# Attention of a ViT layer on one core: value products issued two blocks at a time at every second step, and the gate's sigmoid computed as a tanh

### What does this kernel compute?

```
gate   = jax.nn.sigmoid(to_heads(x @ W_gate.T + b_gate))
scores = jnp.einsum('bhid,bhjd->bhij', q, k) * D ** (-0.5)      # 1024 x 1024 for each head
attn   = jax.nn.softmax(scores, axis=-1)
out    = jnp.einsum('bhij,bhid->bhjd', attn, v) * gate          # summed over the query index i
return x + out @ W_final.T + b_final
```

### What does the change do?

The blocks of one tile were issued at steps 4i+5, 4i+6, 4i+7 and 4i+8. Now two go out at step 4i+5 and two at 4i+7. The gate is stored as tanh(z/2); the values are stored with a factor of 0.5; and the end multiplies the weighed values by (tanh + 1), since sigmoid(z) = 0.5 (1 + tanh(z/2)). The additions on GpSimd and the reciprocals on VectorE are gone, with the waits on them, and the semaphore `g_exp` is named `g_tanh`.

```diff
-        INVERT_AT = {k: (0, q) for q, k in enumerate((11, 14, 17, 18, 21, 23, 26, 29))}
-        INVERT_AT.update({G_STEPS + k: (1, q) for q, k in enumerate((10, 11, 13, 15, 17, 19, 22, 25))})
         WEIGH_AT = {k: [(i, j) for i in range(15) if i != 7 for j in range(4)
-                        if k == min(4 * i + 5 + j, (i // TILES + 1) * G_STEPS - 1)] for k in range(STEPS)}
+                        if k == min(4 * i + 5 + j // 2 * 2, (i // TILES + 1) * G_STEPS - 1)] for k in range(STEPS)}
...
-            def add_one(b, c):
-                for j in (2 * c, 2 * c + 1):
-                    piece = gate[:, j // 2, (j % 2) * HALF:(j % 2 + 1) * HALF]
-                    hold(pool, "g_exp", b * 4 + j + 1)
-                    nc.gpsimd.tensor_scalar(piece, piece, 1.0, None, ALU.add).then_inc(S["g_one"], 1)
...
-                actv(gate[:, c, hf * HALF:(hf + 1) * HALF], spare(hf), ACT.Exp,
-                     bias=nbgate[:, c:c + 1], scale=-1.0).then_inc(S["g_exp"], 1)
+                actv(gate[:, c, hf * HALF:(hf + 1) * HALF], spare(hf), ACT.Tanh,
+                     bias=hbgate[:, c:c + 1], scale=0.5).then_inc(S["g_tanh"], 1)
...
-                    actv(v[:, 2 * j:2 * j + 2, :].rearrange("p t d -> p (t d)"), spare(j), ACT.Identity
-                         ).then_inc(S["v_read"], 1)
+                    actv(v[:, 2 * j:2 * j + 2, :].rearrange("p t d -> p (t d)"), spare(j), ACT.Identity,
+                         scale=0.5).then_inc(S["v_read"], 1)
...
-            V.tensor_scalar(nbgate[:], bgate, -1.0, None, ALU.mult).then_inc(S["setup"], 1)
+            V.tensor_scalar(hbgate[:], bgate, 0.5, None, ALU.mult).then_inc(S["setup"], 1)
...
-            def invert(b, c, q):
-
-                if q % 4 == 0:
-                    wait(dve, "g_one", b * 4 + 2 * c + q // 4 + 1)
-                piece = gate[:, c, q * P:(q + 1) * P]
-                V.reciprocal(piece, piece).then_inc(S["g_ready"], 1)
-
             def gated(b, g):
                 wait(dve, "pv_mm", b * 16 + 8 * (g + 1))
-                wait(dve, "g_ready", b * 16 + 8 * (g + 1))
+                wait(dve, "g_tanh", b * 4 + 2 * (g + 1))
                 for j in range(2):
                     piece = gate[:, g, j * 512:(j + 1) * 512]
-                    V.tensor_tensor(piece, ps[:, O_BANK + j, :], piece, ALU.mult).then_inc(S["og_ready"], 1)
+                    V.scalar_tensor_tensor(piece, piece, 1.0, ps[:, O_BANK + j, :], ALU.add, ALU.mult
+                                           ).then_inc(S["og_ready"], 1)
```

More of the change, by code:

```diff
@@ L96, in vit_layer_kernel @@
         gamma, beta, bgate = vecs[:, 0, :], vecs[:, 1, :], vecs[:, 2, :]
-        nbgate = tensor(sa, "nbgate", [P, DC])
+        hbgate = tensor(sa, "hbgate", [P, DC])
         bfin = tensor(sa, "bfin", [P, D])
@@ L175, in vit_layer_kernel @@
                      "a_ready n_ready xn_ready tr_mm tr_read h_sum ha_ready qk_mm qk_hi qk_lo v_mm v_read "
-                     "g_mm g_exp g_one g_ready stack0 stack1 score_mm max_done exp_done rinv_done vs_ready "
+                     "g_mm g_tanh stack0 stack1 score_mm max_done exp_done rinv_done vs_ready "
                      "pv_mm og_ready fin_mm fin_h h_out xt_mm xt_high xt_read ff_mm ff_act lg_mm lt_ready "
@@ L372, in image @@
                     root(3, b - 1)
-                add_one(b, 0)
                 if before:
@@ L377, in image @@
                     front(b + 1, 1 - par)
-                add_one(b, 1)
             over_images(pool, image)
@@ L531, in final @@
                     elif isinstance(b, int) and b == IMAGES - 1:
-                        wait(pe, "g_exp", b * 4 + 3 + j)
+                        wait(pe, "g_tanh", b * 4 + 3 + j)
                     else:
@@ L667, in image @@
                         if j < 2 and c == 0:
-                            wait(pe, "g_exp", b * 4 + 1 + j)
+                            wait(pe, "g_tanh", b * 4 + 1 + j)
                         project(b, 1, j, c)
@@ L681, in image @@
                         if TURN_AT[k] < 2:
-                            wait(pe, "g_exp", b * 4 + 3 + TURN_AT[k])
+                            wait(pe, "g_tanh", b * 4 + 3 + TURN_AT[k])
                         turn(b + 1, TURN_AT[k])
@@ L796, in high, with gated_tanh @@
                      scale=(SCALE if w == 0 else 1.0)).then_inc(S["qk_hi"], 1)
-            def gated_exp(b, c, hf):
+            def gated_tanh(b, c, hf):
                 wait(act, "g_mm", b * 4 + 2 * c + hf + 1)
-                actv(gate[:, c, hf * HALF:(hf + 1) * HALF], spare(hf), ACT.Exp,
-                     bias=nbgate[:, c:c + 1], scale=-1.0).then_inc(S["g_exp"], 1)
+                actv(gate[:, c, hf * HALF:(hf + 1) * HALF], spare(hf), ACT.Tanh,
+                     bias=hbgate[:, c:c + 1], scale=0.5).then_inc(S["g_tanh"], 1)
             def stage_hidden(b, u):
@@ L840, in image @@
                 for hf in range(2):
-                    gated_exp(b, 0, hf)
+                    gated_tanh(b, 0, hf)
                 for k in range(STEPS):
@@ L857, in image @@
                     if k in GATE_AT and GATE_AT[k][1] == 1:
-                        gated_exp(b, 1, GATE_AT[k][0])
+                        gated_tanh(b, 1, GATE_AT[k][0])
                     if k in QK1_AT and QK1_AT[k][1] == 1:
@@ L1055, in image @@
                         norm_3(b - 1, 1 - par, NORM_AT[k])
-                    if k in INVERT_AT:
-                        invert(b, *INVERT_AT[k])
                     if k in LOW1_AT:
```

### What does the profiler show before the change?

One profiled execution on the slowest core, in us unless ns is written; L12 is line 12 of the kernel. 1 busy time (PEld: TensorE's weight loads), 2 busy tenths in 40 slices (PEclk: granted clock), 3 DMA queues, 4 the chain that ended last, 5 costly groups with the idle time before them and its releaser, 6 DMA issues.

```text
span 1984.7 us, 32992 instructions
## 1 busy us (share of the span) xinstructions
PE 1777.5 (90%) x11396; PEld 1145.5 (58%) x11396; DVE 1257.3 (63%) x2027; ACT 1015.4 (51%) x1692; POOL 357.5 (18%) x271
## 2 busy tenths in 40 slices
PE   8587999999998999999989999999898734899998
PEld 4444455645654564556455645655362523899998
DVE  0357868587856866685858577766828269444443
ACT  1144755674575557556845675575667250222222
POOL 0200210201020111102010301020000052455554
PEclk9788899999999999999999999999799877899999
DMA  3133032403323141315042313412050160566663
GB/s 112 36 91 96 1 101 61 137 17 102 95 88 77 58 117 49 101 49 149 1 105 75 121 39 88 109 65 65 22 149 1 43 210 24 181 204 205 203 199 136
DMA packets 68114, 187.61 MB, mean 95 GB/s; under 512 B 14173, under 2 KB 14829, under 8 KB 67824
## 3 DMA queue, kind: packets, MB, share of 16 engines
q1 hardware_dynamic: 51952, 121.48, 21.6%
q0 software_dynamic: 16000, 63.98, 9.9%
HBM read 84.72 MB, written 51.38 MB: 69 GB/s over the span
## 4 chain that ended last, share of the span: by engine, by line
PE 71%; DVE 16%; issue 8%; ACT 2%; DMA 1%; SPq 1%; POOL 0%; DVEq 0%; ACTq 0%; POOLq 0%
PE ps L487 12%; PE ps L748 10%; PE ps L501 10%; PE ps L454 8%; DVE nmax L1045 6%; PE ps L558 3%; PE ps L736 3%; PE ps L559 3%; PE ps L560 3%; PE ps L475 3%; PE ps L537 3%; PE ps L515 3%; PE ps L586 2%; DVE oh L1102 2%; DVE bst L909 2%
## 5 line engine op out<-in xcount | busy, mean ns | idle before, releaser
L1045 DVE TENSOR_REDUCE nmax<-ps 128x1 f32<-128x1024 f32 x512 | 621.2, 1214 | 245.3 <-PE ps L487 240.0
L852 ACT ACTIVATE pr<-ps,nmax 128x1024 f32<-128x1024 f32 x512 | 570.4, 1114 | 329.4 <-DVE nmax L1045 272.8
L487 PE MATMUL ps<-stk,stq 96*128 96x512 f32 x1024 | 392.9, 466 | 66.0 <-ACT pr L852 38.5
L487 PEld LDWEIGHTS ps<-stk,stq 96*128 96x128 f32 x1024 | 159.4, 192 | 302.1 <-ACT pr L852 166.0
L501 PE MATMUL ps<-pr,vs 128*32 128x256 f32 x4096 | 320.0, 396 | 8.3 <-DVE vs L958 8.3
L748 PE MATMUL ps<-wd,hg 128*128 x1728 | 225.8, 287 | 0.0
L748 PEld LDWEIGHTS ps<-wd,hg 128*128 128x128 f32 x1728 | 213.0, 193 | 0.0
L501 PEld LDWEIGHTS ps<-pr,vs 128*32 128x32 f32 x4096 | 88.2, 109 | 206.8 <-issue 158.8
L889 ACT ACTIVATE hg<-ps 128x512 fp32r<-128x512 f32 x144 | 78.6, 597 | 250.7 <-PE ps L736 250.7
L341 POOL TENSOR_SCALAR vare<-mv 128x8 f32<-128x8 f32 x24 | 5.7, 238 | 1102.1 <-DVE mv L913 1102.1
L454 PE MATMUL ps<-wp,xt 128*128 128x256 f32 x768 | 196.9, 382 | 3.5 <-DVE qk L946 1.4
(11 more groups left out here) (125 smaller groups left out, 2059.3 us busy)
## 6 DMA issues: line engine op xcount, KB each, us to landing
token_rows<-staged SPq DMA_DIRECT2D x128, 256.0 KB, 2.0
xt<-x_in SPq DMA_DIRECT2D x64, 384.0 KB, 3.1
stq<-qk SPq DMA_DIRECT2D x192, 128.0 KB, 2.5
stk<-qk SPq DMA_DIRECT2D x192, 128.0 KB, 2.5
token_rows<-hres POOLq DMA_DIRECT2D x8, 1024.0 KB, 5.2
wd_raw<-w_down SPq DMA_DIRECT2D x16, 512.0 KB, 3.6
rows<-token_rows,slot_from POOLq DMA_INDIRECT x72, 4.7
out<-rows,slot_to POOLq DMA_INDIRECT x72, 2.6
```

The lines of the kernel that those rows point to most:

```text
L487: last = mm(ps[:, 2 * (k % SR) + j, :], stq[:, hh, i * P:(i + 1) * P], stk[:, hh, j * 512:(j + 1) * 512], start=True, stop=True)
L852: actv(pr[:, k % PR, :], ps[:, 2 * (k % SR):2 * (k % SR) + 2, :].rearrange("p a n -> p (a n)"), ACT.Exp, bias=nmax[:, k % 16:k % 16 + 1], ...
L1045: V.reduce_max(nmax[:, k % 16:k % 16 + 1], ps[:, 2 * (k % SR):2 * (k % SR) + 2, :].rearrange("p a n -> p (a n)"), AX_X, negate=True).then_ ...
```

### How long did it take before?

| | before |
|---|---|
| time, median of 3 runs | 1990.52 us (1990.08 to 1991.93) |
| the profiled execution: its own time | 1986.4 us |
| its span in the trace | 1984.7 us |
| TensorE busy | 1777.5 us (90%) |
| VectorE busy | 1257.3 us (63%) |
| ScalarE busy | 1015.4 us (51%) |
| GpSimd busy | 357.5 us (18%) |
| chain that ended last | TensorE 71%, VectorE 16%, issue 8%, ScalarE 2% |

### What did the forecast say?

TensorE was taken to bound the embedding steps, and the loop of score, maximum and exponential group 1. Gains of 11, 20 and about 3 us sum to 34 us, giving 1956 us, between 1938 and 1976.

### Did it help?

The kernel now needs 1.8% less time.

The kernel after takes 1954.0 us (median, 1951.85 to 1956.63), the kernel before 1990.3 us beside it: a ratio of 0.9821 with an interval of 0.9802 to 0.9841, about 36 us or 1.8% less. The profiled execution has a span of 1952.8 us.

The account below looks back on a forecast made before the run.

Parts of the forecast that it names:

- the embedding steps: Steps 8 to 31, all images but the last: pairs of weigh blocks save about 0.14 us each, 11 us over seven images.
- group 1: Steps 32 to 63: removing reciprocals from the chain, with the pairs, wins 2.5 us an image, 20 us over eight images.
- no new wait: Embedding steps: steps of 2.5 and 1.5 us together still exceed the path through maximum and exponential, so no wait is added.
- the one that let pairs only save in group 1: Steps 32 to 63: pairs were counted with the 7.5 us of possible savings, with no cost given for them.
- the one that took 2.5 of the reciprocals' 7.5 us an image as won: Steps 32 to 63: of 7.5 us only 2.5 us count, because the loop of score, maximum and exponential then binds.
- The last image: First half of the last image, which has no embedding: a gain of about 3 us.
- The reciprocals beside the embedding: Embedding steps: removing the reciprocals there gains nothing, being hidden behind TensorE; no separate size given.
- the additions on GpSimd: Gate additions on GpSimd: off the path, so no gain was counted for their removal.
- the changed final product: Final product at the end: stays of the same size, so no term in the sum.
- The strongest way to the other side: ScalarE: tanh needs its own table, six loads an image add 62 us, time about 2005 us; slower overall got 0.07.

### Why the prediction came out right, and which of its terms did not

The time was forecast as 1956 us and measured as 1954.0. That the sum held so closely is luck: the embedding steps gave 18.5 us more than forecast, steps 0 to 8 another 6.5 us that had no term, and group 1 gave nothing where 20 us were forecast.

**The main cause.** TensorE pays about 0.33 us for each trip from its full-width matmuls into the 32-column blocks of the weighing (the values' product with the exponentials) and back, and issuing the blocks in pairs makes about half as many of these trips. A block alone takes 0.57 us and two in a row 1.00, which is 0.14 us for the way in. The score behind a block takes 0.66 us and behind an embedding matmul 0.47, which is 0.19 us for the way back. Where TensorE is busy without a gap, in the embedding steps (8 to 31 of an image's 64, in which it also embeds the next image), this goes straight into the time: two steps went from 4.20 to 3.87 us. With the paired issue alone and the old gate the kernel took 1956.0 us against 1987.2, so that this half of the change carries nearly all of the gain. With the two blocks at the same steps but parted by one embedding matmul, the two steps took 4.20 us again and the embedding steps lost 26.5 of the 29.5 us that they had won; so it is the adjacency, and not that the blocks went out earlier, that gives nearly all of it. The other 3.0 us fit the one block an image that now goes out at step 7 and so ahead of these steps, by an estimate of 0.43 to 0.57 us in each of seven images; no run tests this.

**The embedding steps: right mechanism, term mis-sized.** The prediction took 0.14 us a pair and 11 us in all; measured were 0.33 us a pair and 29.5 us in all (336.3 to 306.8 us over seven images). It expected no new wait there, and TensorE did stay busy for all of the 43.82 us of image 3's steps. It counted the way into the blocks, which two lines of the trace showed side by side, and took the score's 0.66 us as fixed, which stood behind a block in nearly every embedding step before. The trace of the kernel before did hold the hints: the weight load of a score behind a block began only at the block's end, after 0.41 us of idle time, and in group 1 a score behind a full-width projection took 0.47 us (at 762.76 us). The pairs also shortened steps 0 to 8 by 6.5 us, for which the sum had no term.

**Group 1: wrong.** The prediction gave 20 us to the removal of the gate's reciprocals on VectorE and to the pairs in steps 32 to 63 (group 1, the second four heads). Measured over steps 36 to 60, the change gave nothing there: 353.3 us before and 354.0 after. The two halves of the change work against each other in it. With the tanh alone the stage fell to 346.4 us, so the new gate is worth 6.9 us there, against 20 us by the reciprocals' share of the chain (4.5% of the 55 us from 755 to 810 us in image 3, some 2.5 us an image). With the pairs alone it rose to 359.4 us, of which 3.2 us fall to the last image at a lower granted clock and 0.4 us to each of the others. With the tanh, and pairs only in the first half of each image, it was 346.5 us, and the whole kernel took 1939.6 us against 1987.2 before, less than with the full change. Two steps failed: the one that let pairs only save in group 1, and the one that took 2.5 of the reciprocals' 7.5 us an image as won (measured: 0.87). In group 1 the loop of score, maximum and exponential is nearly as long as TensorE's work; a pair of 1.00 us between two scores delays the second of them, its maximum and its exponential, and later scores wait for the exponentials. In image 3's group 1, with the tanh in both, TensorE waited 3.0 us for exponentials with pairs and 0.7 us without; it was busy for 41.36 and 43.25 us, while the stage took 45.25 and 44.25 us. Over images 0 to 6, all at a granted clock of 1.00, pairs cost 6.2 us there with the tanh and 2.8 us with the old gate.

**The last image: the term cannot be read from these times.** It has no embedding, and 3 us were expected in its first half. Steps 8 to 31 gave 1.3 us with the full change and 5.4 us with the tanh alone, but TensorE's granted clock differs there: it was 0.77 before (43.7 us), 0.84 after (42.4 us) and 1.00 with the tanh alone (38.3 us). With the same code in these steps, three kernels with tanh and pairs took 42.4, 40.2 and 39.0 us at 0.84, 0.96 and 1.00. In the kernel before, four of the steps took 8.65 us at 0.50 (1.2 GHz), with TensorE busy throughout, and four 6.57 us at 1.00 (2.4 GHz). Whether the change moves the clock there is not shown. In the last image's steps 36 to 60, at 1.00 in both, the tanh alone gave 41.7 - 40.1 = 1.7 us; at 1.00 in its steps 8 to 31, with the tanh, pairs cost 0.7 us (39.0 against 38.3 us).

**The reciprocals beside the embedding: right.** The prediction called them hidden behind TensorE. With the tanh gate alone VectorE was busy for 33.28 us and not 40.14 in image 3's embedding steps, and the stage took 47.94 us in both. Nor did the additions on GpSimd or the changed final product matter (682 ns before, 685 after).

**The table loads: right.** The strongest way to the other side was that tanh needs a table load of its own. The traces before and after have the same 17 loads, 15 of them at the gelu and the exponential, and none at the tanh. The Trainium skill, in "ScalarE: Activation LUTs" (Table sets), lists tanh in the exponential's set; the trace agrees. The 2005 us given for this rival do not follow from its terms: half of 62 us on top of 1956 is 1987 us.

In sum, of the 33.8 us that the trace shows up to the last exponential, the embedding steps gave 29.5, steps 0 to 8 gave 6.5, the last image's first half 1.3, group 1 took 0.7, and the rest 2.9 us. Of these last, 2.2 us stand in two gaps between images (behind images 2 and 4), where the granted clock was 0.87 and 0.85 after and 0.93 before.

### What carries over to other kernels?

Where TensorE alternates between full-width matmuls and blocks on 32 columns, read both ends of the trip: the first matmul of the block and the first one behind it, and whether weight loads sit idle until the block ends. Grouping blocks pays where TensorE has no gap, and can cost where a loop through other engines is about as long as TensorE's work; decide it for each stage. A piece's share of the chain need not be what its removal gives: here the removal gave about a third of it (0.87 of some 2.5 us an image).

### What did the runs show of the hardware?

In these traces the weights of a full-width matmul are loaded under a full-width matmul that still runs, but hardly under the 32-column blocks: behind a block, the load of the score or of the embedding starts about 0.07 us before the block's end (0.41 us of idle time ahead of it), and the matmul there takes about 0.2 us more, be it a score (0.66 against 0.47 us) or an embedding (0.63 against 0.43). On the way in, the first load of a block likewise has 0.33 us of idle time ahead of it, and a block alone takes 0.57 us where a second one right behind it adds 0.43.

The Trainium skill, in "TensorE: Matmul & The Clock Gate" (The mechanism), says that TensorE pulls a weight load ahead of matmuls in flight when it goes to a row group that is not in conflict or to the background weight buffer. The trace agrees for the score (96 rows) behind an embedding (128 rows), whose load starts 0.3 us before the embedding's end though they share rows; behind a block on 32 columns it is 0.07 us.
